# A decoder kernel: scale rows spread in pairs, by two products in 64 rows of the array each

## The chip, the cores and the metric

The kernel runs on the 8 cores of one Trainium2 chip. Each core computes one batch element from start to end, with all weights read by every core; no data passes between cores. The metric is the device time in microseconds (us) of the slowest core.

## The reference

A decoder of two layers over x (8 x 128 x 512), each layer a self-attention, a cross-attention and a feed-forward part, each with a norm before it and its result added to x. Only the first self-attention bears on the change. Its four weight matrices come as int32 codes with one float32 scale for each group of 128 input rows and each output column:

```
w = codes.astype(jnp.float32) - 8.0
return w * jnp.repeat(scales, 128, axis=0)

q = hidden_states @ _dequant(q_codes, q_scales)      # 512 -> 32 heads x 128
k, v likewise                                        # 512 -> 8 heads x 128
out = softmax(rope(q) rope(k)^T / sqrt(128) + causal) v
return out @ _dequant(o_codes, o_scales)             # 4096 -> 512
```

## The kernel before

The weights come as 77 blocks, each of 128 partitions x 4 tiles x 512 columns of float32 (1 MB), in one order (`ORDER`, from `block_order`). The self-attention has 20 of them, the code blocks: k0, v0, then for each step s of 10 a q block (s below 8), from s = 2 the output block o of step s-2, and k1 and v1 in steps 0 and 1. Up to block 17 a q block has an even number and an o block (or k1, v1) an odd one. Two blocks of the next attention lie among the last two of these code blocks, o6 and o7.

**Loads.** SyncE (SP) issues all DMAs, in one order. There are 5 raw slots, so the load of block n waits until TensorE (PE) has used block n-5 (line 235, semaphore `used`), then issues two halves (line 244). Between the loads stand the DMAs of tables, and those of the scales.

**Dequantisation.** VectorE (DVE) turns each tile of codes into weights in place: (code - 8) x scale row (line 1170, `dequantize`). The scale row (512 numbers) has to stand in all 128 partitions. There are 80 such rows, one for each tile, row r being tile r % 4 of code block r // 4. 14 of them, tile 2 of every block from number 6 on (`SPREAD_BY_DMA`), are spread by a DMA that reads the row from DRAM for each partition (line 567, issued just ahead of its block's load). The other 66 are spread by PE (`broadcast_row`, line 621): a product with one column of a choice matrix as weights, repeated 128 times, and the stack of 64 scale rows as moving data. The stack stands twice, rounded to fp32r in partitions 0 to 63 and the remainder in 64 to 127, so that one product over 128 rows of the array gives the full number in one PSUM bank. The stack is loaded by one DMA at the start (line 572) and, for rows 64 on, one later (line 580).

**The order on PE.** While PE multiplies block n (`project` or `output`, helper line 175, two passes of a matmul for each tile), it spreads the rows of block n+3, one ahead of each of the four tiles as far as there are any (`broadcast_between`, which runs from `rows_until(n-1)` to `rows_until(n)`). At the start more rows are spread, by the numbers in `EARLY_ROWS`. The banks are two, proj1 and turn1, in turns (four for the first 24 rows). So a product waits until DVE has read the same bank's earlier row (`bcast_before`): two PE rows back, four for the early ones. PE takes its instructions in order: what stands behind a waiting product waits too.

**The order on DVE.** A step of the self-attention (`self_attention_step`) dequantises the first two rows spread during q, takes the inverse of the exp sums, dequantises the others, rotates q (lines 1244, 1249), takes the rows spread during the second block, with the low parts of other blocks between, and ends in the row maximum of the scores (line 1291), which PE computes just ahead of the next q block. After step 3 DVE makes the remainder of the second stack (line 1407, `scales_low(1)`), after step 4 three operations on the mask.

Of the kernel before, what the change touches and what calls it, by code (L numbers as in the profile page):

```python
# [15 lines left out]
F32R = mybir.dt.float32r  # L16
I32 = mybir.dt.int32
U8 = mybir.dt.uint8
ALU = mybir.AluOpType
ACT = mybir.ActivationFunctionType  # L20
AX = mybir.AxisListType
# [4 lines left out]
KT = D // 128  # L26
# [61 lines left out]
CODE_NUMBER = {}  # L88
# [5 lines left out]
SCALE_ROWS = 64  # L94
assert len(CODE_NUMBER) * KT <= 2 * SCALE_ROWS

EARLY_ROWS = [9, 13, 19, 6 * KT]


SPREAD_BY_DMA = [r for r in range(EARLY_ROWS[-1], KT * len(CODE_NUMBER)) if r % KT == 2]  # L100
SPREAD_BY_PE = [r for r in range(KT * len(CODE_NUMBER)) if r not in SPREAD_BY_DMA]


def rows_until(n):

    if n + 1 < len(EARLY_ROWS):
        return EARLY_ROWS[n + 1]
    return KT * len([m for m in CODE_NUMBER if m <= n + BCAST_AHEAD])
# [36 lines left out]
def as_f32(ap):  # L145
    return ap.bitcast(F32)
# [153 lines left out]
def decoder(nc, a, out):  # L300
    with ExitStack() as ctx:
        def sb(name, shape, dt=F32):
            return ctx.enter_context(nc.sbuf_tensor(name, shape, dt))

        def sem(name):
            return ctx.enter_context(nc.semaphore(name))

        stream = WeightStream(nc, ctx, a["blocks"])
# [4 lines left out]
        ident = sb("ident", [128, 128])  # L313
# [20 lines left out]
        direct, crossed = sb("direct", [128, TILE]), sb("crossed", [128, TILE])  # L334

        scales = sb("scales", [128, 2, TILE], F32R)
        row_choice = sb("row_choice", [128, 64], F32R)
        cos0, sin0 = sb("cos0", [128, 2, HD]), sb("sin0", [128, 2, HD])
        cos1, sin1 = sb("cos1", [128, 2, HW1]), sb("sin1", [128, 2, HW1])
        causal_raw = sb("causal_raw", [128, S])  # L340
# [4 lines left out]
        scales_raw = head_mask[:, 0:2].rearrange("p s h k -> p s (h k)")  # L345
# [36 lines left out]
        def bcast_bank(r):  # L382

            free = (proj1, turn1, outT_bank, probsT_bank) if r < early_rows else (proj1, turn1)
            return free[SPREAD_BY_PE.index(r) % len(free)]

        def bcast_before(r):

            same = [old + 1 for old in SPREAD_BY_PE if old < r and bcast_bank(old) is bcast_bank(r)]
            return same[-1] if same else 0  # L390
# [51 lines left out]
        scales_loaded = [sem(f"scales_loaded{i}") for i in range(2)]  # L442
# [7 lines left out]
        xT_high, xT_ready = sem("xT_high"), sem("xT_ready")  # L450
        x_biased = sem("x_biased")
        scales_high, scales_ready, choice_ready = sem("scales_high"), sem("scales_ready"), sem("choice_ready")
        bcast_done = sem("scale_broadcast")
        spread_loaded = [sem(f"scale_row_loaded{i}") for i in range(len(spread_rows))]
        context_high, context_ready = sem("context_high"), sem("context_ready")
        small_high, small_ready = sem("small_high"), sem("small_ready")
# [101 lines left out]
        @block.sync  # L558
        def _(sp):
            def load(end):  # L560
                for n in range(stream.next["load"], end):
                    for i, r in enumerate(SPREAD_BY_DMA):
                        if CODE_BLOCKS[r // KT] == n:
                            if i >= len(spread_rows):
                                sp.wait_ge(stream.dequantized, SPREAD_BY_DMA[i - len(spread_rows)] + 1)
                            row = a["scales0"][r // SCALE_ROWS, r % SCALE_ROWS]
                            sp.dma_start(spread_rows[i % len(spread_rows)], row.partition_broadcast(128))\
                              .then_inc(spread_loaded[i % len(spread_rows)], 16)
                    stream.load(sp, n + 1)

            sp.dma_start(ident[:], a["ident"]).then_inc(ident_loaded, 16)
            sp.dma_start(scales_raw[:, 0, :], a["scales0"][0]).then_inc(scales_loaded[0], 16)
            sp.dma_start(x[:], a["x"]).then_inc(x_loaded, 16)
            load(2)
            for to, name in ((cos0, "cos0"), (sin0, "sin0")):
                sp.dma_start(to[:], a[name]).then_inc(rope_loaded, 16)
            load(RAW_SLOTS)
            sp.dma_start(causal_raw[:], a["causal"]).then_inc(causal_loaded, 16)
            load(RAW_SLOTS + 2)
            sp.dma_start(scales_raw[:, 1, :], a["scales0"][1]).then_inc(scales_loaded[1], 16)  # L580
            load(RAW_SLOTS + 3)
            for to, name in tables:
                sp.dma_start(to[:], a[name]).then_inc(tables_loaded, 16)  # L583
            load(2 * RAW_SLOTS + 1)
            sp.dma_start(masked_scores[:], a["contextT"]).then_inc(context_loaded, 16)
            sp.dma_start(small_raw[:], a["small"]).then_inc(small_loaded, 16)
            for s in range(STEPS):
                load(NUMBER[CROSS0, "v", s])
                if s == 1:
                    sp.wait_ge(stream.dequantized, KT * len(CODE_NUMBER))  # L590
                    for to, name in rows:
                        sp.dma_start(to[:], a[name].partition_broadcast(128)).then_inc(rows_loaded, 16)
                if s >= 3:
                    sp.wait_ge(biased, s - 3 + 1)
                if s == 2:
                    sp.wait_ge(stream.dequantized, KT * len(CODE_NUMBER))
                sp.dma_start(head_mask[:, s % 3], a["position_bias"][s]).then_inc(head_bias_loaded[s % 3], 16)
                if s == 5:
                    sp.wait_ge(small_ready, 1)
                    sp.dma_start(bias_v, a["bias_v"].partition_broadcast(128)).then_inc(bias_v_loaded, 16)  # L600
            load(BLOCKS)
            for half in range(2):
                cols = slice(half * D // 2, (half + 1) * D // 2)
                sp.wait_ge(out_ready, half + 1)
                sp.dma_start(out[:, cols], x[:, cols]).then_inc(y_stored, 16)
            sp.wait_ge(y_stored, 32)
# [3 lines left out]
        def _(pe):  # L610
            def broadcast_row(r):

                if r in SPREAD_BY_DMA:
                    return
                if r % SCALE_ROWS == 0:
                    pe.wait_ge(choice_ready, 1)
                    pe.wait_ge(scales_ready, r // SCALE_ROWS + 1)
                if bcast_before(r) > 0:
                    pe.wait_ge(stream.dequantized, bcast_before(r))
                row = r % SCALE_ROWS  # L620
                pe.matmul(bcast_bank(r), row_choice[:, row:row + 1].broadcast_to([128, 128]),  # L621
                          scales[:, r // SCALE_ROWS, :], start=True, stop=True).then_inc(bcast_done, 1)

            def turn(bank, tok, last_inc, heads=range(G)):
                for h in heads:
# [3 lines left out]
            def broadcast_between(n, kt):  # L629

                if n < CODE_END:
                    first, end = rows_until(n - 1), rows_until(n)
                    for r in range(first + (end - first) * kt // 4, first + (end - first) * (kt + 1) // 4):
                        broadcast_row(r)
# [306 lines left out]
        def _(act):  # L941
# [137 lines left out]
                        act.activation(small_w[:, HI], small_raw[:], ACT.Copy).then_inc(small_high, 1)  # L1079

            def scales_high_part(stack):
                act.wait_ge(scales_loaded[stack], 16)
                act.activation(scales[:, stack, :], scales_raw[:, stack, :], ACT.Copy).then_inc(scales_high, 1)

            scales_high_part(0)
# [61 lines left out]
        def _(dve):  # L1147
# [8 lines left out]
            def dequantize(rows):  # L1156

                for r in rows:
                    n, kt = CODE_BLOCKS[r // KT], r % KT
                    if kt % 2 == 0:  # L1160
                        stream.wait_loaded(dve, n, kt // 2)
                    if r in SPREAD_BY_DMA:
                        i = SPREAD_BY_DMA.index(r)
                        dve.wait_ge(spread_loaded[i % len(spread_rows)], 16 * (i // len(spread_rows) + 1))
                        row = spread_rows[i % len(spread_rows)]
                    else:
                        dve.wait_ge(bcast_done, SPREAD_BY_PE.index(r) + 1)
                        row = bcast_bank(r)
                    raw = stream.raw_tiles(n, kt, kt + 1)
                    dve.scalar_tensor_tensor(raw, raw.bitcast(I32), 8.0, row, ALU.subtract, ALU.mult)\  # L1170
                       .then_inc(stream.dequantized, 1)
# [222 lines left out]
            def values_back(i):  # L1394
# [3 lines left out]
                dve.tensor_tensor(v_all[:, i * D:(i + 1) * D], bank_of((CROSS1, "v", i)),  # L1398
                                  bias_v[:, i * D:(i + 1) * D], ALU.add).then_inc(dve_read, 1)

            dve.wait_ge(ident_loaded, 16)

            dve.tensor_tensor(row_choice[:], ident[:, 0:64], ident[:, 64:128], ALU.add).then_inc(choice_ready, 1)

            def scales_low(stack):
                dve.wait_ge(scales_high, stack + 1)
                dve.tensor_tensor(scales[64:128, stack, :], scales_raw[64:128, stack, :],  # L1407
                                  as_f32(scales[64:128, stack, :]), ALU.subtract).then_inc(scales_ready, 1)

            scales_low(0)  # L1410
            dve.wait_ge(x_loaded, 16)
# [75 lines left out]
            for half in range(2):  # L1487
                some = slice(half * G, (half + 1) * G)
# [246 lines left out]
```

## Time and profile before

| | |
|---|---|
| time, median of 2 runs | 421.02 us (419.70 and 422.33) |
| time of the profiled execution | 417.93 us |
| its span, slowest core | 416.4 us (cores 409.1 to 416.4) |
| PE / PEld / DVE / ACT / POOL busy | 90% / 64% / 70% / 58% / 28% |
| chain that ended last | PE 58%, DMA 15%, DVE 12%, issue 7%, SP queue 4%, ACT 3% |
| DMA | 90.49 MB, mean 217 GB/s |
| mean granted TensorE clock | 0.975 (core 0) |

PE is matmul, PEld is the weight load of TensorE, POOL is GpSimd. The chain is followed back from the last instruction through whatever released each one. A busy share is an average over the whole span, and so the rows further down are taken by stretch. The self-attention with dequantised weights fills about the first 134 us.

### The profile page before, as it was taken

To read this page: it belongs to the slowest core of one execution; us is meant where nothing else is said; L and a number is where in the kernel's file an instruction comes from. 1 tells how busy PE (TensorE), PEld (TensorE's weight loads), DVE (VectorE), ACT (ScalarE), POOL (GpSimd) and SP (SyncE) were. 2 spreads that over 40 slices of the span, in tenths; PEclk is the share of its full clock that TensorE was granted. 3 is DMA by queue.
4 is the path that set the end of the run, shared out by engine and by line. 5 is a ranking of instruction groups with operands and counts; after the bars stand their busy time and mean duration, and the time that the engine had idled before them with its cause. 6 is when DMAs were issued, how large, how long until landed. Compare 5 with 4: busy or idle time off the path is not lost.

```text
span 416.4 us, 6376 instructions; the slowest of 8 cores (409.1 to 416.4 us)
## 1 busy us (share of the span) xinstructions
PE 372.8 (90%) x1681; PEld 266.6 (64%) x1681; DVE 292.4 (70%) x441; ACT 240.1 (58%) x541; POOL 116.9 (28%) x96
## 2 busy tenths in 40 slices
PE   2899879999999777899899998788899989999996
PEld 1344435555566566688688876666668766787764
DVE  2587555776474988989858878665796358888733
ACT  4012334344664678878768887338384367888630
POOL 0012111001321111122021146744720086674501
PEclk9999999999999999999989999669999899999999
DMA  7998999777897999989999954962246047881000
GB/s 197 290 290 213 193 282 283 268 231 219 252 273 171 309 307 340 338 266 287 320 327 345 299 187 149 323 233 99 104 131 223 2 131 230 251 261 38 0 2 25
DMA packets 28754, 90.49 MB, mean 217 GB/s; under 512 B 4352, under 2 KB 5120, under 8 KB 28720
## 3 DMA queue, kind: packets, MB, share of 16 engines
q1 hardware_dynamic: 28720, 90.09, 70.5%
q8 instruction: 15, 0.25, 0.2%
q14 instruction: 19, 0.16, 0.2%
HBM read 89.81 MB, written 0.26 MB: 216 GB/s over the span
## 4 chain that ended last, share of the span: by engine, by line
PE 58%; DMA 15%; DVE 12%; issue 7%; SPq 4%; ACT 3%; DVEq 0%; POOL 0%; ACTq 0%; POOLq 0%
PE proj_bank L159 10%; DMA weights_raw<-weights_q 9%; PE y_bank L159 6%; PE y_bank L175 6%; PE proj_bank L164 5%; PE proj_bank L175 4%; PE score_bank L768 4%; PE y_bank L164 4%; DVE weights_split L275 4%; DMA weights_raw<-weights_o 3%; DMA weights_raw<-weights_v 3%; PE turn_bank L626 3%; PE outT_bank L790 3%; PE probsT_bank L626 3%; SPq L583 2%
## 5 line engine op out<-in xcount | busy, mean ns | idle before, releaser
L267 POOL TENSOR_TENSOR weights_split<-weights_raw,weights_split 128x512 fp32r<-128x512 f32 x67 | 94.5, 1432 | 138.1 <-DVE masked_scores L1288 94.5
L257 ACT ACTIVATE weights_split<-weights_raw 128x1024 fp32r<-128x1024 f32 x114 | 116.3, 1054 | 28.6 <-PE y_bank L164 8.2
L275 DVE TENSOR_TENSOR weights_split<-weights_raw,weights_split 128x1024 fp32r<-128x1024 f32 (+1 forms) x89 | 116.3, 1346 | 10.6 <-ACT weights_split L257 8.9
L159 PE MATMUL proj_bank<-weights_split,contextT 128*128 128x512 f32 x160 | 43.5, 412 | 2.0 <-DVE v_step L1382 1.6
L175 PE MATMUL y_bank<-weights_raw,v_step 128*128 128x512 f32 x88 | 43.3, 592 | 0.0
L159 PE MATMUL proj_bank<-weights_split,xT 128*128 128x512 f32 x144 | 39.2, 416 | 3.0 <-ACT xT L953 1.8
L159 PE MATMUL y_bank<-weights_split,outT 128*128 128x512 f32 x144 | 37.0, 399 | 0.2 <-ACT outT L992 0.2
L159 PEld LDWEIGHTS proj_bank<-weights_split,contextT 128*128 128x128 f32 x160 | 30.2, 194 | 10.3 <-issue 4.1
L983 ACT ACTIVATE probs<-score_bank,neg_max 128x128 f32<-128x128 f32 x74 | 26.2, 368 | 14.3 <-DVE neg_max L1291 14.2
L159 PEld LDWEIGHTS proj_bank<-weights_split,xT 128*128 128x128 f32 x144 | 26.8, 196 | 8.9 <-issue 3.9
L1543 POOL TENSOR_TENSOR q_tok<-direct,crossed 128x512 f32<-128x512 f32 x9 | 11.7, 1305 | 71.6 <-DVE crossed L1249 71.2
L159 PEld LDWEIGHTS y_bank<-weights_split,outT 128*128 128x128 f32 x144 | 27.0, 190 | 7.2 <-issue 0.7
L175 PE MATMUL proj_bank<-weights_raw,v_step 128*128 128x512 f32 x64 | 31.5, 592 | 0.0
L621 PE MATMUL proj_bank<-scales,row_choice 128*128 128x512 f32 x26 | 17.8, 684 | 10.9 <-DVE scales L1407 7.4
L1291 DVE TENSOR_REDUCE neg_max<-score_bank 128x4 f32<-128x512 f32 (+1 forms) x19 | 12.8, 674 | 20.8 <-PE score_bank L768 19.2
L974 ACT ACTIVATE probsT<-probsT_bank 128x512 f32<-128x512 f32 (+1 forms) x24 | 13.8, 576 | 23.5 <-PE probsT_bank L626 23.5
L1170 DVE SCALAR_TENSOR_TENSOR weights_raw<-weights_raw,proj_bank 128x512 f32<-128x512 int32 x26 | 17.8, 684 | 10.9 <-DMA weights_raw<-weights_q 9.1
L1010 ACT ACTIVATE qT<-turn_bank 128x512 f32<-128x512 f32 x17 | 10.1, 595 | 21.7 <-PE turn_bank L626 21.7
L175 PEld LDWEIGHTS y_bank<-weights_raw,v_step 128*128 128x128 f32 x88 | 16.0, 190 | 10.4 <-issue 9.3
L626 PEld LDWEIGHTS probsT_bank<-ident,probs 128*128 128x128 f32 x104 | 12.2, 141 | 15.9 <-issue 15.0
L164 PE MATMUL proj_bank<-weights_split,contextT 128*128 128x512 f32 x80 | 22.2, 399 | 0.0
L1170 DVE SCALAR_TENSOR_TENSOR weights_raw<-weights_raw,turn_bank 128x512 f32<-128x512 int32 x27 | 18.4, 682 | 5.3 <-DMA weights_raw<-weights_o 4.5
(222 smaller groups left out, 650.3 us busy)
## 6 DMA issues: line engine op xcount, KB each, us to landing
weights_raw<-weights_q SPq DMA_DIRECT2D x50, 512.0 KB, 8.1
weights_raw<-weights_o SPq DMA_DIRECT2D x50, 512.0 KB, 6.7
weights_raw<-weights_k SPq DMA_DIRECT2D x24, 512.0 KB, 9.6
weights_raw<-weights_v SPq DMA_DIRECT2D x24, 512.0 KB, 9.0
head_mask<-in_position_bias SPq DMA_DIRECT2D x8, 256.0 KB, 8.7
head_mask<-in_scales SPq DMA_DIRECT2D x6, 256.0 KB, 7.8
kT_step<-in_scales SPq DMA_DIRECT2D x4, 256.0 KB, 9.3
weights_raw<-weights_moe_a SPq DMA_DIRECT2D x2, 512.0 KB, 5.5
```

What stands on the lines that cost most here:

```text
L159: pe.matmul(out, stationary(HI, kt), moving(part, kt), start=first and kt == 0 and part == HI, stop=False, skip_group_check=True)
L164: done = pe.matmul(out, stationary(LO, kt), moving(HI, kt), start=False, stop=last and kt == KT - 1, skip_group_check=True)
L175: done = pe.matmul(out, stationary(kt), moving(kt), start=first and kt == 0, stop=last and kt == KT - 1, skip_group_check=True)
L257: act.activation(self.split_tiles(n, HI, half * h, half * (h + 1)), self.raw_tiles(n, half * h, half * (h + 1)), ACT.Copy).then_inc(self.h ...
L267: pool.tensor_tensor(self.split_tiles(n, LO, t, t + 1), self.raw_tiles(n, t, t + 1), as_f32(self.split_tiles(n, HI, t, t + 1)), ALU.subtra ...
L275: dve.tensor_tensor(self.split_tiles(n, LO, a, z), self.raw_tiles(n, a, z), as_f32(self.split_tiles(n, HI, a, z)), ALU.subtract).then_inc( ...
L621: pe.matmul(bcast_bank(r), row_choice[:, row:row + 1].broadcast_to([128, 128]), scales[:, r // SCALE_ROWS, :], start=True, stop=True).then ...
L626: last = pe.transpose(bank[:, h * 128:(h + 1) * 128], tok[:, h * 128:(h + 1) * 128], ident[:])
L768: last = pe.matmul(bank[:, h * 128:(h + 1) * 128], qT[:, h, :], keys, start=not masks, stop=True, skip_group_check=True)
L974: act.activation(probsT[:, cols_of(heads)], turned_probs(layer, s, part)[0][:, cols_of(heads)], ACT.Copy)\
L983: last = act.activation(probs_slot(layer, s)[:, h * S:(h + 1) * S], src[:, h * S:(h + 1) * S], ACT.Exp, bias=neg_max[:, slot(layer, s), h: ...
L1170: dve.scalar_tensor_tensor(raw, raw.bitcast(I32), 8.0, row, ALU.subtract, ALU.mult)\
```

## The change

The 64 rows of a stack no longer stand in the order 0 to 63 twice. Even rows stand in partitions 0 to 63 and odd ones in 64 to 127: 32 roundings and 32 remainders in each half, brought there by four DMAs for each stack in the place of one. A row is spread by a product over 64 rows of the array; two rows, r and r+1, are issued one behind the other, in different halves of the array and into different banks, once both banks are free. The remainders now have the sign turned (high part minus raw), and the choice matrix holds -1 for high and +1 for low, so the two are as before in sum: `is_low` and `row_sign` are set by eight small memsets, the choice matrix by a reduction and a product. The rows spread by DMA are still 14, but they are tiles 2 and 3 of every second block from number 6 on (even numbers). The early numbers become even.

```
-EARLY_ROWS = [9, 13, 19, 6 * KT]
+EARLY_ROWS = [8, 12, 18, 6 * KT]
-SPREAD_BY_DMA = [r for r in range(EARLY_ROWS[-1], KT * len(CODE_NUMBER)) if r % KT == 2]
+SPREAD_BY_DMA = [r for r in range(EARLY_ROWS[-1], KT * len(CODE_NUMBER)) if r // KT % 2 == 0 and r % KT >= 2]
...
-        row_choice = sb("row_choice", [128, 64], F32R)
+        row_choice = sb("row_choice", [128, 32], F32R)
...
+            def load_scales(stack):
+
+                for quarter in range(4):
+                    sp.dma_start(scales_raw[32 * quarter:32 * (quarter + 1), stack, :],
+                                 a["scales0"][stack, quarter // 2:SCALE_ROWS:2]).then_inc(scales_loaded[stack], 16)
...
-            sp.dma_start(scales_raw[:, 0, :], a["scales0"][0]).then_inc(scales_loaded[0], 16)
+            load_scales(0)
...
-            sp.dma_start(scales_raw[:, 1, :], a["scales0"][1]).then_inc(scales_loaded[1], 16)
+            load_scales(1)
...
-                if r in SPREAD_BY_DMA:
+                if r in SPREAD_BY_DMA or r % 2:
                     return
...
-                if bcast_before(r) > 0:
-                    pe.wait_ge(stream.dequantized, bcast_before(r))
-                row = r % SCALE_ROWS
-                pe.matmul(bcast_bank(r), row_choice[:, row:row + 1].broadcast_to([128, 128]),
-                          scales[:, r // SCALE_ROWS, :], start=True, stop=True).then_inc(bcast_done, 1)
+                for row in (r, r + 1):
+                    if bcast_before(row) > 0:
+                        pe.wait_ge(stream.dequantized, bcast_before(row))
+                choice = r % SCALE_ROWS // 2
+                for row in (r, r + 1):
+                    part = slice(64 * (row % 2), 64 * (row % 2 + 1))
+                    pe.matmul(bcast_bank(row), row_choice[part, choice:choice + 1].broadcast_to([64, 128]),
+                              scales[part, r // SCALE_ROWS, :], start=True, stop=True, skip_group_check=True)\
+                        .then_inc(bcast_done, 1)
...
-                        dve.wait_ge(bcast_done, SPREAD_BY_PE.index(r) + 1)
+                        dve.wait_ge(bcast_done, SPREAD_BY_PE.index(r | 1) + 1)
...
+            for quarter in range(4):
+                some = slice(32 * quarter, 32 * (quarter + 1))
+                dve.memset(is_low[some], quarter % 2).then_inc(signs_set, 1)
+                dve.memset(row_sign[some], 2 * (quarter % 2) - 1).then_inc(signs_set, 1)
             dve.wait_ge(ident_loaded, 16)
-            dve.tensor_tensor(row_choice[:], ident[:, 0:64], ident[:, 64:128], ALU.add).then_inc(choice_ready, 1)
+            dve.tensor_reduce(chosen[:], ident[:].rearrange("p (q r) -> p r q", q=4), AX.X, ALU.add).then_inc(choice_ready, 1)
+            dve.wait_ge(choice_ready, 1)
+            dve.wait_ge(signs_set, 2 * 4)
+            dve.tensor_scalar(row_choice[:], chosen[:], row_sign[:], None, ALU.mult).then_inc(choice_ready, 1)
...
-                dve.tensor_tensor(scales[64:128, stack, :], scales_raw[64:128, stack, :],
-                                  as_f32(scales[64:128, stack, :]), ALU.subtract).then_inc(scales_ready, 1)
+                dve.scalar_tensor_tensor(scales[:, stack, :], scales_raw[:, stack, :], is_low[:],
+                                         as_f32(scales[:, stack, :]), ALU.mult, ALU.subtract).then_inc(scales_ready, 1)
```

## Rows read from the trace of the kernel before

**Rows 1.** Busy time by stretch: stretch, length, engines (instructions), clock, DMA share, GB/s

```profile
3.00:12.00 9.00, 3.90 (x10) 2.30 (x10) 2.88 (x6) 4.81 (x10) 0.94 (x4) 1.00 1.02 272
...
18.00:31.00 13.00, 11.88 (x36) 6.36 (x37) 11.18 (x19) 1.90 (x4) 1.27 (x1) 1.00 1.00 308
...
42.00:76.00 34.00, 30.07 (x112) 16.39 (x111) 19.04 (x34) 12.83 (x39) 3.81 (x3) 1.00 0.98 260
76.00:123.00 47.00, 47.00 (x181) 27.56 (x180) 31.45 (x55) 25.23 (x76) 9.19 (x7) 1.00 0.78 239
...
135.00:210.00 75.00, 63.97 (x334) 51.87 (x333) 66.37 (x90) 57.90 (x98) 10.42 (x9) 1.00 0.98 312
```

**Rows 2.** Chain of waits, 72 to 121 us: start, us, what

```profile
72.93 0.14 issue
73.07 0.47 PE proj_bank L621
73.54 0.86 PE y_bank L175 x2
...
76.81 0.23 PE turn_bank L621
...
87.92 0.23 PE turn_bank L621
...
99.03 0.23 PE turn_bank L621
...
119.86 0.23 PE turn_bank L621
120.09 0.47 PE proj_bank L159 x2
```

**Rows 3.** Timeline of SP's queue: start, us, queue, line, operation

```profile
1.52 0.42 SPq L572 DMA_DIRECT2D head_mask<-in_scales  x1
1.99 0.42 SPq L573 DMA_DIRECT2D x_stream<-in_x  x1
...
27.50 0.44 SPq L567 DMA_DIRECT2D head_mask<-in_scales  x1
30.89 0.81 SPq L244 DMA_DIRECT2D weights_raw<-weights_o  x2
...
40.31 0.43 SPq L567 DMA_DIRECT2D bias_o<-in_scales  x1
```

**Rows 4.** Timeline of PE, the spreading products that waited for DVE

```profile
47.20 0.47 PE L621 MATMUL proj_bank<-scales,row_choice 128*128 128x512 f32 x1 [1.19 <-DVE weights_raw L1170]
55.82 0.47 PE L621 MATMUL turn_bank<-scales,row_choice 128*128 128x512 f32 x1 [1.66 <-DVE weights_raw L1170]
61.36 0.47 PE L621 MATMUL proj_bank<-scales,row_choice 128*128 128x512 f32 x1 [0.73 <-DVE weights_raw L1170]
73.07 0.47 PE L621 MATMUL proj_bank<-scales,row_choice 128*128 128x512 f32 x1 [0.35 <-DVE weights_raw L1170]
```

**Rows 5.** Timeline of PE and its weight loads at the end of the kernel

```profile
411.74 0.39 PE L164 MATMUL y_bank<-weights_split,xT 128*128 128x512 f32 x1
412.05 0.29 PEld L937 LDWEIGHTS y_bank<-up_w,probsT 48*128 48x128 f32 x2 [0.36 <-issue]
412.05 1.12 PE L937 MATMUL y_bank<-up_w,probsT 48*128 48x512 f32 x2
```

**Rows 6.** Timeline of DVE: the second row it dequantises in steps 4, 5, 6, 8

```profile
78.96 0.68 DVE L1170 SCALAR_TENSOR_TENSOR weights_raw<-weights_raw,proj_bank 128x512 f32<-128x512 int32 x1
89.64 0.68 DVE L1170 SCALAR_TENSOR_TENSOR weights_raw<-weights_raw,proj_bank 128x512 f32<-128x512 int32 x1
100.45 0.69 DVE L1170 SCALAR_TENSOR_TENSOR weights_raw<-weights_raw,proj_bank 128x512 f32<-128x512 int32 x1
121.17 0.68 DVE L1170 SCALAR_TENSOR_TENSOR weights_raw<-weights_raw,proj_bank 128x512 f32<-128x512 int32 x1
```

**Rows 7.** Timeline of DVE at the start: its wait ahead of the remainders

```profile
6.59 0.69 DVE L1407 TENSOR_TENSOR scales<-head_mask,scales 64x512 fp32r<-64x512 f32 x1 [3.40 <-ACT scales L1083]
```

More of the change, by code:

```diff
@@ L336, in decoder @@
         scales = sb("scales", [128, 2, TILE], F32R)
-        row_choice = sb("row_choice", [128, 64], F32R)
+        row_choice = sb("row_choice", [128, 32], F32R)
+        chosen = sb("chosen", [128, 32])
+        is_low, row_sign = sb("is_low", [128, 1]), sb("row_sign", [128, 1])
         cos0, sin0 = sb("cos0", [128, 2, HD]), sb("sin0", [128, 2, HD])
@@ L452, in decoder @@
         scales_high, scales_ready, choice_ready = sem("scales_high"), sem("scales_ready"), sem("choice_ready")
-        bcast_done = sem("scale_broadcast")
+        bcast_done, signs_set = sem("scale_broadcast"), sem("signs_set")
         spread_loaded = [sem(f"scale_row_loaded{i}") for i in range(len(spread_rows))]
@@ L611, in broadcast_row @@
             def broadcast_row(r):
-                if r in SPREAD_BY_DMA:
+                if r in SPREAD_BY_DMA or r % 2:
                     return
                 if r % SCALE_ROWS == 0:
-                    pe.wait_ge(choice_ready, 1)
+                    pe.wait_ge(choice_ready, 2)
                     pe.wait_ge(scales_ready, r // SCALE_ROWS + 1)
-                if bcast_before(r) > 0:
-                    pe.wait_ge(stream.dequantized, bcast_before(r))
-                row = r % SCALE_ROWS
-                pe.matmul(bcast_bank(r), row_choice[:, row:row + 1].broadcast_to([128, 128]),
-                          scales[:, r // SCALE_ROWS, :], start=True, stop=True).then_inc(bcast_done, 1)
+                for row in (r, r + 1):
[7 more added lines that the diff above has]
+                        .then_inc(bcast_done, 1)
             def turn(bank, tok, last_inc, heads=range(G)):
@@ L1081, in scales_high_part @@
             def scales_high_part(stack):
-                act.wait_ge(scales_loaded[stack], 16)
+                act.wait_ge(scales_loaded[stack], 64)
                 act.activation(scales[:, stack, :], scales_raw[:, stack, :], ACT.Copy).then_inc(scales_high, 1)
```

## The prediction

> **What bounds the kernel now.** I read the busy time by stretch first, then the chain of waits, then the timelines of the engines where the chain changes hands. By stretch the first self-attention falls into two parts [rows 1]. From 3 to 76 us the DMA engines are all but full (share 1.02, 1.00 and 0.98 in three stretches of it): here the loads set the pace, with PE busy 11.88 of 13 us between 18 and 31. From 76 to 123 us the DMA share is 0.78 and PE is busy without a gap (47.00 of 47.00 us): here PE's own order is the path, and each spreading product stands on it with 0.23 us [rows 2]. A spreading product that had to wait takes 0.47 us there, as it has no product before it to hide its fill. Between the parts PE is tied to the loads by those products: four of them in blocks 5, 6, 7 and 9 waited 1.19, 1.66, 0.73 and 0.35 us for DVE's dequantisation of a tile that had only just landed [rows 4]. TensorE's granted clock is 1.00 of 2.4 GHz in all these stretches [rows 1], so the clock is no term.
>
> **What the change costs and gives.**
>
> *The start.* The scales take four DMAs where one stood. Two issues stand 0.47 us apart on SP (1.52, 1.99) [rows 3], so x and every weight load are issued 3 x 0.47 = 1.4 us later. The bytes are the same, and the DMA engines are full from 3 us on [rows 1], so what is not asked for in that time is not made up: I take +1.4 us. Bounds: 0 (if other blocks in flight cover it) and +1.4.
>
> *The second stack and the other DMAs.* Three more issues come ahead of block 7's load, at about 0.47 us: 1.4 us. SP had issued the last one before it at 27.50 + 0.44 and then waited to 30.89, 2.95 us [rows 3]; block 7 also loses its row DMA (0.44). So nothing, and if that cover is gone block 7 comes up to 1.0 us later. Block 8 now has two row DMAs ahead of its load, and its load stood directly behind one at 40.31 with no wait: +0.4 us [rows 3]. Later blocks wait for a free slot; nothing.
>
> *DVE at the start.* The memsets need no input and lie ahead of the first landing. The reduction and the product take at most 0.69 us each, as the larger remainder operation does, 1.4 of the 3.40 us that DVE waited for the scales [rows 7]: nothing. The remainder takes 128 partitions instead of 64, over the same 512 columns: nothing.
>
> *The order of waits, 42 to 76 us.* Both rows of a pair go out only when both banks are free. With two banks the pair waits for the PE row just before it, where a row waited for the one before that. In an even block (n+3 odd, two pairs) the second pair stands ahead of tile 2 and needs both first rows of block n+3; before, the last row stood ahead of tile 3 and needed one. Each such wait that is real (block 4, and block 6 with its 1.66 us) ends one dequantisation later, 0.68 [rows 6], and has one more tile behind it, 0.86 [rows 2]: 2 x 1.5 = +3.1 us. In an odd block (n+3 even) only the first pair is left, which needs no tile of block n+3: the waits of 1.19, 0.73 and 0.35 us go, -2.3 us. What is late next there is PE's own order, so I count it whole. Net +0.8; bounds -2.3 (no later wait costs) and +3.1. Stretch so far: 1.4 + 0.4 + 0.8 = +2.6 us.
>
> *The products, 76 to 123 us.* 21 spreading products of 0.23 us are on PE's path now (4.8 us). After it there are 22, in 11 pairs, one more as the last block's third row comes back to PE. If two products in different halves run side by side a pair takes 0.23 plus the price of changing from 128 to 64 rows and back. The trace has no two products side by side: a pair costs between 0.23 and 0.46. I take 0.23, since the two weight loads of 48 rows at the end took 0.29 us together [rows 5], less than one behind the other, as loads of the same narrow rows already overlap. The change of rows has one instance there: the last full product ends at 411.74 + 0.39 = 412.13, the two passes in 48 rows at 413.17, 1.04 us later against 0.86 for two such passes in 128 rows [rows 2, 5]: 0.18 us. The way back is not in the trace. Bounds for both together: 0, and twice what an empty array costs, 0.47 - 0.23 = 0.24 for the fill [rows 2] and 0.15 for a weight load that nothing hides (27.56 us of 180 loads [rows 1]), 0.78. I take 0.18, the one change seen. So 11 x 0.41 - 4.8 = -0.3 us; bounds -2.3 and +6.3.
>
> *The new wait in that stretch.* In steps 4, 5, 6 and 8 the second pair of a block needs DVE's second dequantisation, which follows the row maximum. It ends 0.68 us after its start; then 0.14 of release and 0.47 for a product into an idle array [rows 2, 6]: done at 80.25, 90.93, 101.74 and 122.46. Without a wait it would be done at the step's first product (76.81, 87.92, 99.03, 119.86) + 0.23 + 1.72 for two tiles (0.94 in step 8) + 0.23: 78.99, 90.10, 101.21 and 121.26 [rows 2]. Differences 1.26, 0.83, 0.53, 1.20, in all 3.8 us; the pair's own price ahead of it (0.18) takes 0.7 off. +3.1 us; bounds 0 (DVE early enough because PE is late) and 3.8. Behind the waiting pair stand the last two tiles of q, then the rotation on DVE.
>
> *Afterwards.* From 135 to 210 us the DMA share is 0.98 again [rows 1], but those loads wait for slots that PE frees, so I pass the delay on whole.
>
> Sum: 2.6 - 0.3 + 3.1 = +5.4 us. The profiled execution took 417.9 us, 416.4 of it span; it would become 423.3. It lies 3.1 below the median of the two runs (421.0); the three executions have a mean of 420.0, on which the sum gives 425.4 us. I predict that, 1% above the median. A measurement of this kernel tells about 2% (8.4 us) from no change.
>
> **A rule on the change of rows.** The rows show 0.18 us for one change [rows 5]. The Trainium skill, TensorEngine Tiling, Key Properties, says that a change of tiling mode drains TensorE. By that rule each pair would pay for an emptied array twice, and this is the second rival below. The same skill (TensorE: Matmul & The Clock Gate, Part 3) has products in different row groups start about 4 ns apart; by it a pair costs one product, and no run here shows it yet.
>
> **The rivals.**
> *Pairs are free and the waits are covered.* Against the forecast: price 0 for the change of rows, DVE's second row in time. 76 to 123 us gives -2.3, the odd blocks' waits -2.3, the start +1.8, and the waits of blocks 4 and 6 half (+1.5): -1.3 us, 418.7. For it: PE idles 1.66 us in block 6 anyway. Against it: the four differences above are over 0.5 us each. It ends within 2%.
> *The array empties at each change (the slow side).* Place: ahead of and behind each of the 11 pairs after 76 us and of the 5 between 18 and 31 us, where PE is nearly full [rows 1]. Price 0.78: 11 x 1.01 - 4.8 = +6.3, and 5 x (0.78 - 0.23) = +2.8; the new waits shrink by 0.78 each to 1.0; with the 2.6: +12.7, 432.7 us. It decides (over 429.4) from about 0.55 us for both changes: 11 x (0.55 + 0.23) - 4.8 = 3.8, 1.6 early, waits 1.7, with 2.6 is 9.7. For it: the rule. Against it: 0.18 in the one instance.
> *The pair does not overlap.* 11 x 0.23 = 2.5 more: 427.9; nothing in the rows excludes it.
> *Faster by over 2%* would need all gains and more than any row holds.
>
> **How the numbers follow.** Forecast (422 to 429) 0.47; free pairs 0.29; emptied array 0.13; no overlap 0.08; other 0.03. Range 417.5 to 432.0: below it is half of the third of the free case that has no start delay, above it most of the emptied array. Faster by over 2%: 0.03. Slower: the emptied array and a little of the forecast's and no-overlap tails, 0.16. Within 2%: 0.81.
>
> **What would show it.** The first weight load issued 1.4 us later on SP; block 8's load behind two row DMAs. No spreading product with a wait for DVE in blocks 5, 7 and 9; in even blocks one at the second pair, of 0.4 to 1.2 us in steps 4, 5, 6 and 8. The two products of a pair starting within some 0.1 us, or 0.23 apart if they do not overlap. From the end of a tile ahead of a pair to the end of the tile behind it 0.86 + 0.41 us; 1.9 (0.86 + 1.01) would be the emptied array. The forecast is wrong if the last q block ends as early as before, or if the stretch from the first to the eighth step loses more than 6 us.

## The result

The changed kernel takes 424.17 us, the median of 26 runs, against 420.69 us of 25 runs of the kernel before: a ratio of 1.0092, with a 95% interval of 1.0065 to 1.0118, or +3.9 us (2.7 to 5.0). That is no change by the 2% bound and a small, real loss. A few executions of either kernel ran slower as a whole, at a lower granted clock; the medians count them and the ratio leaves them out, so it is not their quotient. I had forecast 425.4 us, +5.4 us on the mean of three executions. Its profiled execution took 424.56 us, with a span of 423.0 us on core 7 (cores 415.1 to 423.0). That core is the slowest of them, so the lines below are from core 0 (span 418.2 us) where they are compared with core 0 of before, and medians over the cores are used for the sum.

The weight loads at the start, timeline of SP's queue, core 0 of the changed kernel (start, us, line, operation):

```profile
1.50 1.81 SPq L576 DMA_DIRECT2D head_mask<-in_scales  x4
3.36 0.42 SPq L581 DMA_DIRECT2D x_stream<-in_x  x1
3.82 0.91 SPq L244 DMA_DIRECT2D weights_raw<-weights_k  x2
```

x is issued at 3.36 where it was 1.99 [rows 3]: +1.37 us, as forecast.

PE between 42 and 76 us, the same core, spreading products (line 632): the second pair of block 4 (both products), then one product each of block 5's pair, block 6's second, block 7's, block 8's second and block 9's:

```profile
42.97 0.47 PE L632 MATMUL proj_bank<-scales,row_choice 64*128 64x512 f32 x1 [0.94 <-DVE weights_raw L1182]
42.97 0.50 PE L632 MATMUL turn_bank<-scales,row_choice 64*128 64x512 f32 x1
45.75 0.49 PE L632 MATMUL proj_bank<-scales,row_choice 64*128 64x512 f32 x1
...
55.18 0.49 PE L632 MATMUL proj_bank<-scales,row_choice 64*128 64x512 f32 x1
...
57.52 0.50 PE L632 MATMUL proj_bank<-scales,row_choice 64*128 64x512 f32 x1
...
66.79 0.50 PE L632 MATMUL proj_bank<-scales,row_choice 64*128 64x512 f32 x1
...
69.14 0.49 PE L632 MATMUL proj_bank<-scales,row_choice 64*128 64x512 f32 x1
```

The two of a pair start together. The waits of blocks 5, 7 and 9 [rows 4] are gone; block 4's second pair waits 0.94 us; block 6, which waited 1.66 us before, has no wait on this core. These waits differ much from core to core, in the kernel before too, so one core tells little of them. Over the eight cores and two profiles of the changed kernel (the second is the last experiment), the second pair waits in block 4 on nine of sixteen cores, in block 6 on five and in block 8 on seven. In blocks 5, 7 and 9 there is one wait left, of 0.66 us; in the kernel before their waits come to 9.9 us over eight cores.

The path in the stretch that PE fills, chain of waits, the same core (start, us, what):

```profile
76.12 0.42 PE proj_bank L632
...
76.84 0.74 DVE scales L1425
77.58 1.21 DVE weights_raw L1182 x2
...
78.92 0.46 PE proj_bank L632
79.39 0.03 PE turn_bank L632
79.42 1.91 PE proj_bank L175 x4
81.33 0.42 PE proj_bank L632
81.75 0.01 PE turn_bank L632
81.76 1.91 PE y_bank L175 x4
...
87.12 0.23 PE score_bank L762
...
88.25 0.42 PE proj_bank L632
...
99.00 0.23 PE score_bank L762
...
109.97 0.24 PE score_bank L762
```

A pair takes 0.42 us on the path where one product took 0.23, its second product next to nothing (0.01 to 0.05), and the two tiles behind it take 1.91 where two tiles take 2 x 0.86 = 1.72 [rows 2]. So a pair costs 0.42 + 0.19 = 0.61 to 0.62 us: 0.23 for the product and about 0.19 for each of the two changes of rows. Ahead of the waiting pair in step 4 DVE makes the remainder of the second stack (line 1425, 0.74 us), between the row maximum and the two tiles that the pair waits for; in step 5 the three operations on the mask stand in that place.

I use one measure below, read from the timeline of PE: the **stretch** from the start of step 3's mask product (line 750 before, 762 after) to the end of the last output product of the first self-attention. It is 59.2 us in the kernel before and 62.7 us in the changed one, and on the eight cores of each it agrees within 0.06 us: in these two profiles no load delays it. In some later ones a core or two are up to 1 us longer, so I give its median. Medians of the cores, in us:

| | first mask | step 3's mask | stretch | end of stretch | first mask of the next attention | its last | span |
|---|---|---|---|---|---|---|---|
| before | 35.1 | 73.9 | 59.2 | 133.1 | 148.2 | 250.9 | 414.9 |
| changed | 37.8 | 75.3 | 62.7 | 138.0 | 151.1 | 253.7 | 418.8 |
| difference | +2.6 | +1.4 | +3.5 | +4.9 | +2.9 | +2.8 | +3.9 |

The loss of the stretch can be counted whole, step by step (from one mask product to the next): 12.13, 11.87, 10.98, 10.35 and, from the last mask to the end, 17.36 us, for 11.11, 11.11, 10.42, 10.42 and 16.16. With 0.23 for each old product and 0.62 for each pair, the products give (3 pairs for 6) +0.48, +0.48, (2 for 3) +0.55, (1 for 3) -0.07, (2 for 3) +0.55, in sum +2.0. What is left is waiting: 0.54, 0.28, 0.01, 0.00 and 0.65, in sum +1.5. Step 6, where nothing stands between the row maximum and the two tiles, has no wait. By this comparison it is the remainder and the mask operations that bring it in steps 4 and 5, and in the last step the shorter product ahead of the second pair (0.94 us for 1.72).

### The profile page after: what moved, and what is told of

It is laid out like the page before. It is cut to its first block, busy times and chain, and to the rows that moved or that the text cites. A ratio compares the mean times of both kernels' runs of the same rounds, so it can differ in the third digit from the quotient of the medians.

```text
span 423.0 us, 6393 instructions; the slowest of 8 cores (415.1 to 423.0 us)
## 1 busy us (share of the span) xinstructions
PE 380.6 (90%) x1681; PEld 262.5 (62%) x1681; DVE 291.8 (69%) x450; ACT 240.9 (57%) x541; POOL 116.8 (28%) x96
## 4 chain that ended last, share of the span: by engine, by line
PE 69%; DVE 13%; DMA 8%; issue 6%; ACT 3%; SPq 1%; DVEq 0%; POOL 0%; ACTq 0%; POOLq 0%
PE proj_bank L159 11%; PE y_bank L175 9%; PE y_bank L159 6%; PE proj_bank L175 6%; PE proj_bank L164 6%; PE score_bank L780 4%; PE y_bank L164 4%; PE turn_bank L638 4%; DVE weights_split L275 3%; PE probsT_bank L638 3%; DMA weights_raw<-weights_k 3%; PE outT_bank L802 3%; PE proj_bank L632 3%; DMA weights_raw<-weights_o 3%; DMA weights_raw<-weights_v 2%
## 5 line engine op out<-in xcount | busy, mean ns | idle before, releaser
L159 PE MATMUL proj_bank<-weights_split,contextT 128*128 128x512 f32 x160 | 42.7, 407 | 2.4 <-DVE weights_split L275 1.2
L159 PE MATMUL y_bank<-weights_split,outT 128*128 128x512 f32 x144 | 37.8, 405 | 0.3 <-ACT outT L1004 0.2
L159 PEld LDWEIGHTS proj_bank<-weights_split,contextT 128*128 128x128 f32 x160 | 29.1, 188 | 10.9 <-issue 5.0
L175 PE MATMUL proj_bank<-weights_raw,v_step 128*128 128x512 f32 x64 | 33.5, 648 | 0.0
L632 PE MATMUL proj_bank<-scales,row_choice 64*128 64x512 f32 x27 | 14.6, 542 | 16.0 <-DVE scales L1425 8.6
L638 PE MATMUL probsT_bank<-ident,probs 128*128 128x128 f32 x104 | 16.4, 279 | 8.8 <-DVE probs L1319 8.4
L632 PEld LDWEIGHTS proj_bank<-scales,row_choice 64*128 64x128 f32 x27 | 5.4, 201 | 29.9 <-issue 29.0
```

Of the source, the lines that this page charges most:

```text
L159: pe.matmul(out, stationary(HI, kt), moving(part, kt), start=first and kt == 0 and part == HI, stop=False, skip_group_check=True)
L175: done = pe.matmul(out, stationary(kt), moving(kt), start=first and kt == 0, stop=last and kt == KT - 1, skip_group_check=True)
L632: pe.matmul(bcast_bank(row), row_choice[part, choice:choice + 1].broadcast_to([64, 128]), scales[part, r // SCALE_ROWS, :], start=True, st ...
L638: last = pe.transpose(bank[:, h * 128:(h + 1) * 128], tok[:, h * 128:(h + 1) * 128], ident[:])
```

## The experiments

Eleven runs, on three chips. The ratio is to the kernel before on the same chip, with its 95% interval; where a time in us is given for it, it is that share of 420.7 us. Stretches and mask products are medians of the cores of one profiled execution.

### Pairs with products over 128 rows

```
+                if r in SPREAD_BY_DMA or r % 2:
...
+                for row in (r, r + 1):
+                    pe.matmul(bcast_bank(row), row_choice[:, row % SCALE_ROWS:row % SCALE_ROWS + 1].broadcast_to([128, 128]),
+                              scales[:, r // SCALE_ROWS, :], start=True, stop=True).then_inc(bcast_done, 1)
```

The order, the waits and the rows by DMA are those of the changed kernel.

> The order of the changed kernel (pairs, both banks free, rows by DMA in every second block) with the products of the kernel before: 128 rows, one DMA for each stack. 'Stretch' is the time on one core from the mask product of step 3 to the end of the last output product of the first self-attention: 59.2 us before, 62.7 after, the same within 0.02 us on all eight cores. Theory (in the changed kernel a change of rows costs 0.39 us a pair, and the new wait of the second pair 1.5 us in all): a pair costs 0.46, so 22 x 0.23 - 21 x 0.23 = +0.2, and the waits grow by 0.16 each to some 2.1: 61.5 us. Rival (the new wait hardly counts, the narrow products are all of it): 59.4 us. Whole time: +2 us on before by the theory, 0 by the rival.

Measured: stretch 62.4 us on all cores, ratio 1.0066 (1.0028 to 1.0105), +2.8 us. The chain of waits, core 0:

```profile
89.80 1.20 DVE weights_raw L1171 x2
...
91.13 0.47 PE proj_bank L622
91.60 0.23 PE turn_bank L622
91.83 1.72 PE proj_bank L175 x4
```

Here a pair has 0.23 for each product and no price behind it (1.72), and the stretch is still 3.2 us over before. Counted as above, the products are +0.2 and the waits 3.0: more than the 2.1 that I had expected. So of the 3.5 us lost in the stretch, 3.2 come with the new order alone (rows in pairs, and the other rows by DMA; a run below parts the two). The narrow products add 0.3 only, since PE loses in the changes of rows what it would otherwise wait for DVE. The rival is out; the theory was 0.9 us too low.

### Narrow products, one at a time

```
+                if bcast_before(r) > 0:
+                    pe.wait_ge(stream.dequantized, bcast_before(r))
                 choice = r % SCALE_ROWS // 2
+                part = slice(64 * (r % 2), 64 * (r % 2 + 1))
+                pe.matmul(bcast_bank(r), row_choice[part, choice:choice + 1].broadcast_to([64, 128]), ...)
```

> The changed kernel's layout and products over 64 rows, but one at a time, in the order and with the rows by DMA of the kernel before. Theory: each product alone pays both changes of rows, 0.62 us for 0.23: 21 x 0.39 = +8.2, a stretch of 67.4 us, and a whole time some 8 to 12 us above before. Rival (the price belongs to the pair, two products that start together, not to the change of rows): the stretch stays at 59.2 to 60 us.

Measured: stretch 67.4 us, as the theory said to 0.1 us; ratio 1.0431 (1.0388 to 1.0474), +18 us, more than the 8 to 12 us expected. The chain, core 0:

```profile
111.83 0.42 PE turn_bank L630
112.25 1.05 PE proj_bank L175 x2
113.30 0.42 PE proj_bank L630
113.72 1.91 PE proj_bank L175 x4
```

One product shows the same 0.42 ahead and 0.19 behind as a pair. The price belongs to the change between 128 and 64 rows, and the second product of a pair is free. A product over half of the rows is then 2.7 times as dear as one over all, and a pair 1.35 times as dear as two. The first mask comes at 42.6 us, +7.4, so in the first 35 us the narrow products stand on the path too.

### The second pair one tile later

```
+                    a, z = ((0, 2), (2, 2), (2, 2), (2, 4))[kt] if count == 4 and first >= EARLY_ROWS[-1] else \
+                        (count * kt // 4, count * (kt + 1) // 4)
```

> The changed kernel with the second pair of a block ahead of tile 3 in the place of tile 2 (rows from 24 on). Theory: the waits of 0.55, 0.29 and 0.66 us in steps 4, 5 and 8 go, as PE comes 0.86 us later: stretch 62.7 - 1.5 = 61.2 us, whole time 1 to 2 us under the changed kernel. Rival (DVE then has the last two rows too late for what follows, the rotation of q): stretch 62.7 or more.

Measured: stretch 62.6 us, ratio 1.0125 (1.0089 to 1.0161): no gain, as the rival said. The chain, core 0:

```profile
91.39 2.77 PE proj_bank L175 x6
94.16 0.43 PE proj_bank L632
...
95.34 0.69 DVE weights_raw L1185
...
96.17 0.47 PE proj_bank L632
```

The wait of the second pair is gone (2.77 is three tiles and the change back), but the next block's pair at 96.17 waits for the rows that this late pair brought. With two banks and both asked for at once, PE and DVE take turns; moving a pair moves the wait. What I had named as the rival's place, the rotation of q, is not where it lies.

### DVE takes the rows ahead of the row maximum

```
-                dequantize(rows_during(tasks[0])[:2])
+                if s < 3:
+                    dequantize(rows_during(tasks[0])[:2])
...
+                    if s >= 2:
+                        dequantize(rows_during(step_blocks(layer, s + 1)[0])[:2])
                     row_max(layer, s)
```

> The changed kernel with DVE's order turned at one place from step 2 on: the first two rows spread during the next q block are dequantised ahead of the row maximum, not behind it. Theory: the second pair's wait (1.5 us in the stretch) is DVE's row maximum, 0.6 us, and the small work behind it; it goes: stretch 62.7 to 61.2 us, whole time 1 to 1.5 us under the changed kernel. Rival (the row maximum, now 1.3 us later, holds up the exps and the turning of the probabilities): 62.7 us or more.

Measured: stretch 65.4 to 66.6 us, ratio 1.0189 (1.0153 to 1.0226), the highest of the kernels with pairs; whether it is 2% slower stays unclear. The chain, core 0:

```profile
93.40 1.91 PE proj_bank L175 x4
95.32 0.43 PE proj_bank L632
95.75 1.93 PE proj_bank L175 x4
...
97.90 0.69 DVE weights_raw L1182
...
98.73 0.46 PE proj_bank L632
```

So the second pair's wait was the row maximum and what stands behind it, as the theory said (no wait ahead of 95.32; this is step 5, with the mask operations). Again it comes back one pair later (98.73), as the inverse of the exp sums now comes later and with it the last two rows. In step 7 of core 0 the chain goes on through the row maximum, the exps and the rotation.

### The scales by one DMA

```
-                for quarter in range(4):
-                    sp.dma_start(scales_raw[32 * quarter:32 * (quarter + 1), stack, :],
-                                 a["scales0"][stack, quarter // 2:SCALE_ROWS:2]).then_inc(scales_loaded[stack], 16)
+                sp.dma_start(scales_raw[:, stack, :], a["scales0"][stack]).then_inc(scales_loaded[stack], 16)
```

> The changed kernel with the stacks laid out by the host so that one DMA brings each. Theory: the weight loads are issued 1.4 us sooner and the first mask product comes 1.4 us sooner; the stretch stays at 62.7; whole time about 1 us under the changed kernel. Rival (the start's delay is covered by the loads that fill the DMA engines anyway): no difference in the first mask product nor in the whole time.

Measured: ratio 1.0146 (1.0113 to 1.018), no gain. The first mask comes at 36.9 us, 0.9 sooner than in the changed kernel; step 3's mask at 79.0, 3.7 later. The stretch stays at 62.7. The chain, core 0:

```profile
59.05 9.38 DMA weights_raw<-weights_o
...
69.20 0.69 DVE weights_raw L1180
...
70.03 0.46 PE proj_bank L630
70.49 0.04 PE turn_bank L630
70.53 3.54 PE proj_bank L175 x4
```

Block 8's second pair waits for block 11's load, which took 9.38 us, and two tiles of q stand behind it. On core 7 of the changed kernel the same wait shows (a load of 10.64 us), on core 0 not. It shows on seven cores here, on two in the first profile of the changed kernel and on five in the second, so it differs between executions of one kernel and need not come from this edit. What makes that load slow isn't settled.

### The kernel before with four DMAs for each stack

```
+            for quarter in range(4):
+                some = slice(32 * quarter, 32 * (quarter + 1))
+                sp.dma_start(scales_raw[some, 0, :], a["scales0"][0, some]).then_inc(scales_loaded[0], 16)
...
```

The second stack is brought in the same way.

> The kernel before with each stack of scales brought by four DMAs of 32 partitions; nothing else. Theory: every weight load of the start is issued 1.4 us later, the first mask product of the first self-attention comes about 0.9 us later (35.1 us, median of the cores, to 36.0), and the stretch from step 3's mask to the last output product stays at 59.2; the whole time moves by 0.9 us at most, as the full DMA engines between 42 and 76 us give some back. Rival (the start's delay passes on whole): +1.4 us in the first mask and in the whole time.

Measured: first mask 36.6 us, +1.5; step 3's mask 73.8, -0.1; stretch 59.2; ratio 1.0018 (0.9984 to 1.0051), +0.8 us (-0.7 to +2.1). This decides nothing. The kernels with a delay, below, start as the kernel before does: in the four profiles of that start the first mask comes at 35.1, 35.7, 35.8 and 37.8 us and step 3's at 73.9, 74.8, 72.2 and 74.6. Both differences here are smaller than that variation, and the interval of the whole time holds 0 as well as 1.4 us.

### The kernel before with the other rows by DMA

```
-SPREAD_BY_DMA = [r for r in range(EARLY_ROWS[-1], KT * len(CODE_NUMBER)) if r % KT == 2]
+SPREAD_BY_DMA = [r for r in range(EARLY_ROWS[-1], KT * len(CODE_NUMBER)) if r // KT % 2 == 0 and r % KT >= 2]
```

> The kernel before with the 14 rows by DMA moved to the last two of every second block; products over 128 rows, one by one, each waiting for the row two before it. Theory (what costs is the pair's wait, not the place of the rows by DMA): 22 products in the place of 21, a stretch of 59.4 to 59.6 us, whole time within 0.5 us of before. Rival (four rows of one block in a row are too many for DVE): a stretch over 61 us.

Measured: stretch 60.3 us, 0.7 over the theory's upper end, ratio 1.0043 (1.0007 to 1.0079), +1.8 us. One product more gives 0.2; waits of 0.45 us in step 4 and 0.37 in the last give the rest. So the four rows in a row do cost, +1.1 us of the 3.2 of the whole order. The other 2.1 (60.3 to 62.4) are the pairing itself: that the second product and both waits stand where the first one stood.

### A delay on PE in the last step, of two sizes

```
-                        pe.matmul(heads4(score_bank(layer, s, part))[:, heads.start:heads.stop], identR[:], added,
+                        for _ in range(17 if (layer, s) == (SELFATT, STEPS - 1) else 1):
+                            pe.matmul(heads4(score_bank(layer, s, part))[:, heads.start:heads.stop], identR[:], added,
```

The second kernel has 33 in the place of 17, in the same step (number 7, the last with a q block).

> The kernel before with 16 more mask products ahead of the scores of the last step of the first self-attention, into the same bank that the last of them starts anew: PE is 16 x 0.23 = 3.7 us longer there. It measures what of a delay in that stretch reaches the end. Theory (some is taken up by the loads of the next attention, which go on while PE is late): whole time +2 to +3 us. Rival (all loads wait for slots that PE frees): +3.7 us.

> The kernel before with 32 more mask products in step 7: 7.4 us more on PE. If a fixed amount is taken up (about 2.7 us by the delay of 3.7 us, which left some 0.9), the whole time rises by 4.6 us. If a share is taken up, it rises by about 1.8 us. If nothing is, by 7.4 us.

Measured: with 3.7 us more on PE (stretch 62.9) the ratio is 1.0022 (0.9964 to 1.008), +0.9 us (-1.5 to +3.4); with 7.3 us more (stretch 66.5) it is 1.0107 (1.007 to 1.0144), +4.5 us (3.0 to 6.1). That fits a fixed amount of about 2.8 us that is taken up, as the second expectation had it; a share, or nothing, lies outside the second interval. From the end of the stretch to the next attention's first mask it is 14.5 us before (12.3 to 16.3 on its cores) and 12.3 us with either delay, on fourteen of their sixteen cores. So 2.2 of the 2.8 us are won there. The chain of the first one, core 0:

```profile
116.45 3.91 PE score_bank L751 x17
...
132.29 3.45 PE y_bank L175 x8
135.80 6.84 DMA weights_raw<-weights_k
```

The first half of block k, issued at the end of the stretch, takes 6.84 us here. In the kernel before the same load is issued at 134.41 us and lands 9.59 us later, at 144.00, behind loads of v and q that were not through. The first half of v was issued 7 us ahead of the end of the stretch in both kernels; it landed 0.6 us ahead of that end here and 2.1 us behind it before.

### The same delay in step 4

```
-                        for _ in range(17 if (layer, s) == (SELFATT, STEPS - 1) else 1):
+                        for _ in range(17 if (layer, s) == (SELFATT, 4) else 1):
```

The line taken out is that of the kernel with the delay in the last step.

> The kernel before with 16 more mask products ahead of the scores of step 4, not of step 7: again 16 x 0.23 = 3.7 us more on PE, at the start of the stretch that PE fills alone. Theory (what takes a delay up lies behind this stretch, at the start of the next attention, and takes about the same wherever in the stretch PE was late): as with the delay in step 7, whole time +0.5 to +1.5 us. Rival (an early delay moves all later loads and passes on, only a late one is taken up): +3 to +3.7 us.

Measured: stretch 62.9 us, ratio 1.0139 (1.0082 to 1.0196), +5.8 us (3.5 to 8.2): the rival. An early delay is not taken up; the gap to the next attention is 15.4 us. The loads have moved along with it: on core 1 the first half of v is issued 7.0 us ahead of the end of the stretch and lands 2.6 us behind it, as in the kernel before. That it cost more than the 3.7 us put in is within the interval. On six of the eight cores the granted clock falls to its lower level (1.2 GHz) within that gap (0.86 in the mean on core 0 from 138 to 150 us, against 1.00 with the late delay of 3.7 us), on one core with that late delay and on none with that of 7.3. So a part of this gap may be the clock; but the two cores without a fall have 14.7 us, and not 12.3.

### The changed kernel again

No edit: the changed kernel as it stands.

> The changed kernel once more, beside these on the same chip, for a ratio to the same runs of before: +3.9 us as on record. By the theory its stretch of 62.7 us is 3.5 over 59.2 like the kernels with a delay of 3.7 us; what it loses beyond such a kernel comes from ahead of the stretch (first mask product +2.6 us, step 3's mask +1.4).

Measured: ratio 1.008 (1.0044 to 1.0115), +3.4 us, stretch 62.7 us on all cores. The first mask comes at 38.0 and step 3's at 77.2 us, 1.9 later than in its first profile: what lies ahead of the stretch moves by some us between executions, the stretch does not. The gap to the next attention is 13.6 us, where it was 12.7 in the first profile and 14.5 before.

## Why the prediction was right, and where its steps were not

The forecast, no change by the 2% bound and leaning slower, held, as did its range. The sum of +5.4 us met +3.9, by terms that erred in both directions; that it came so near is in part luck.

- **The start, +1.4.** The issue is 1.37 us later. How much of it reaches the end is open: the kernel before with four DMAs is +0.8 us (-0.7 to +2.1), which holds both bounds of the term, and its mask products lie within the variation of an unchanged start. The other issues on SP cost nothing that the runs show.
- **The order of waits from 42 to 76 us, +0.8.** The sign of both parts held: blocks 5, 7 and 9 all but cease to wait, and second pairs do, with two tiles behind each. They wait in blocks 4 and 6, as forecast, and in block 8, which I had not named. The -2.3 was read on one core: over the eight cores of the kernel before the waits of those odd blocks come to 1.2 us a core. What the term is worth by itself no run shows. At step 3, where I had summed +2.6 with the start, the two profiles of the changed kernel lie at 75.3 and 77.2 us and the four with the start of the kernel before at 72.2 to 74.8, 2.4 us apart in the mean.
- **The price of a pair, 0.41.** The two products do run side by side; the term mis-sized is the change of rows, taken as 0.18 for both ways and measured as 0.39. The one instance [rows 5] was a change into 48 rows and it was right in size (0.19 is what one way costs); the way back costs as much, and I had left it out. This made the term 11 x 0.61 - 4.8 = +1.9 in the place of -0.3.
- **The new wait, +3.1.** It lay in steps 4, 5 and 8, as forecast, and in step 6 by 0.01 only; it came to 1.5 us. I had taken 0.18 off each for the pair ahead. In fact 0.39 came off for it and 0.19 for the second pair's own way in, which the wait covers: 0.68, 0.25, 0 and 0.62 by the prediction's own differences, 1.55. The two errors nearly cancel: measured 3.5 for the two terms, forecast 2.8. The kernel with 128-row pairs shows why they would: price and wait stand in the same place and cover one another, so that without the price the waits come to 3.0 us.
- **Afterwards, all of it passed on.** This step failed. 4.9 us at the end of the stretch were 2.9 at the next attention's first mask. The delays of 3.7 and 7.3 us in the last step lost 2.8 us of themselves; one in step 4 lost nothing that can be seen. So a part of the changed kernel's loss, at most about what arises behind the last mask product (17.36 against 16.16, 1.2 us), is taken up by loads that were issued already. How much of the 2.0 us is this, and how much is the variation of one execution, the runs don't separate.
- **The rivals.** That the pairs are free is out by 0.39 us each. That the array empties at each change, at 0.78 a pair, is out as well: it is half of that. The mark set for it, from the end of the tile ahead of a pair to the end of the tile behind, comes to 0.42 + 1.05 = 1.47 us, between the forecast's 1.27 and the emptied array's 1.9. The Trainium skill's rule (TensorEngine Tiling, Key Properties) is that changing the tiling mode drains TensorE. The trace agrees that each change has a price, 0.19 us, which is less than the 0.24 of a fill; that the array is drained it doesn't show. The Trainium skill has it (TensorE: Matmul & The Clock Gate, Part 3) that products in different row groups start about 4 ns apart. The trace agrees: the pair's weight loads and products start within 0.01 us (below).

In the stretch the clock was no term: from 76 to 123 us it is 1.00 on all eight cores of both kernels. From 42 to 76 us it is 1.00 on core 0 of both, 0.95 on one core of the kernel before, and 0.95 and 0.90 on two of the changed one; the 0.90 is on core 7, the slowest.

```profile
42.00:76.00 34.00, 33.06 (x122) 16.72 (x121) 21.28 (x38) 14.91 (x48) 4.26 (x4) 1.00 0.93 267
76.00:123.00 47.00, 46.33 (x166) 23.37 (x164) 29.90 (x53) 23.60 (x69) 9.19 (x7) 1.00 0.71 221
```

These are the rows by stretch of core 0 (columns as in [rows 1]). PE is no longer without a gap between 76 and 123 us (46.33 of 47.00): the missing 0.67 us are the waits for DVE that fall in it.

No run beat the kernel before: the two changes of rows (0.39 us) cost more than the product that a pair spares (0.23), and the order that pairs need costs more still. Narrow pairs that ask for each bank by itself, or with more banks than two, were not tried.

## What to carry to other kernels

A matmul over part of the array's rows among others over all of them pays at both ends, here 0.19 us each, against 0.23 for a whole product of 512 columns: a pair costs 0.62 us for the 0.46 of two full products. By these numbers two pairs in a row would cost 2 x 0.23 + 0.39 = 0.85 us for 0.92, an estimate that no run tests. Two producers' buffers that are asked for at once are one buffer: with two banks a pair has no lookahead (2.1 us of the stretch here), and an edit that moves such a wait along the order finds it at the next pair, so count the wait again before the move. And ask where in a stretch time is lost or won: late in it, loads already under way took up some 2.8 us, early in it nothing that can be seen. Last, where waits depend on loads, read them on all cores and in two executions before one is called a place.

## What the runs showed of the hardware

Two products over rows 0 to 63 and 64 to 127, of 128 x 512 output into different banks, run side by side at no cost for the second, weight loads included. Timeline of PE's weight loads and products, core 0 of the changed kernel:

```profile
88.17 0.18 PEld L632 LDWEIGHTS proj_bank<-scales,row_choice 64*128 64x128 f32 x1
88.17 0.18 PEld L632 LDWEIGHTS turn_bank<-scales,row_choice 64*128 64x128 f32 x1
88.60 0.30 PEld L175 LDWEIGHTS proj_bank<-weights_raw,v_step 128*128 128x128 f32 x2 [0.24 <-issue]
...
88.17 0.49 PE L632 MATMUL proj_bank<-scales,row_choice 64*128 64x512 f32 x1
88.18 0.49 PE L632 MATMUL turn_bank<-scales,row_choice 64*128 64x512 f32 x1
88.60 1.98 PE L175 MATMUL proj_bank<-weights_raw,v_step 128*128 128x512 f32 x4
```

The next full weight load starts 0.43 us after theirs. In the kernel before the weight load of such a product:

```profile
87.65 0.19 PEld L621 LDWEIGHTS turn_bank<-scales,row_choice 128*128 128x128 f32 x1
```

It starts 0.27 us ahead of the end of the product before it (87.92 [rows 2]) and is covered whole. The pair's starts at 88.17, 0.08 us ahead of that end (88.25), and takes 0.18: by my estimate from these rows some 0.1 of the 0.19 us is a weight load that nothing hides. What the rest is, an emptied array or something else, stays open. The price of a change of rows was the same to 0.02 us wherever the chain showed it, in pairs and in single products.
